# Graph network on one core: where one layer's scatters are issued, and how node stages, turns and recurrent steps are laid out

## The edit

Nine of the 101 turns of scatters leave the attention layer. `k.spare = (1, 1, 1, 1, 3, 2)` says where they go: one turn each to the end of the harmonic layer, to the score projection, to the tables and to the end of the maxima, three to the output stage and two to the networks. The tiles a_inner and their semaphores belong to the whole program now.

```
+def load_inner(k, sp, i, q, first=False):
+    c = i * Q + q
+    if not first:
+        sp.wait_ge(k.scattered[q], i * (16 * U))
+    sp.dma_start(k.inner[q][:, :, 0:EH], k.hid_dram[...]).then_inc(k.inner_in[q], 16)
+    sp.dma_start(k.inner[q][:, :, EH:EROW], k.tail_dram[...]).then_inc(k.inner_in[q], 16)
+def scatter_inner(k, pool, i):
+    for q in range(Q):
+        pool.wait_ge(k.inner_in[q], i * 32 + 32)
+        pool.sem_inc(k.scattering, 1)
+        for u in range(U):
+            to = k.inner[q][:, u, E_TO:E_TO + 1].bitcast(I32)
+            k.nc.gpsimd.indirect_dma_start(k.fine_rows, ..., k.inner[q][:, u, :], None).then_inc(k.scattered[q], 16)
...
 # attention_layer, SP: nine times eleven turns, ten of them with loads for scatters; AWAY = 9, SPAN = 11, EARLY = 4
+            with sp.Fori(0, AWAY) as b:
+                for x in range(SPAN - 1):
+                    turn(b * SPAN + x, b * (SPAN - 1) + (x + EARLY))
+                turn(b * SPAN + (SPAN - 1))
+            for i in range(AWAY * SPAN, k.TURNS):
+                turn(i, i - AWAY + EARLY)
 # attention_layer, POOL
-            each_turn(pool, 0, k.TURNS, turn)
-            for q in range(Q):
-                pool.wait_ge(scattered[q], k.TURNS * (16 * U))
+            each_turn(pool, EARLY, k.TURNS - LATE, lambda i: scatter_inner(k, pool, i))
```

In the harmonic layer ACT copies h_turned ahead of the one-hots of its chunk:

```
             for q in range(Q):
                 c = i * Q + q
+                act.wait_ge(flipped, c + 1)
+                nc.scalar.activation(turned[q % 2][0:D, :], turned_ps[:, :], ACT.Copy).then_inc(flat, 1)
                 act.wait_ge(free, c + 1)
                 one_hot_away(k, s, c, hot[q], near)
-                act.wait_ge(flipped, c + 1)
-                nc.scalar.activation(turned[q % 2][0:D, :], turned_ps[:, :], ACT.Copy).then_inc(flat, 1)
                 act.wait_ge(near, c + 1)
                 one_hot_of(k, hot[q]).then_inc(made, 1)
```

```
-                for done, at in ((k.first_keys_in, slice(0, k.AHEAD)), (k.keys_in, slice(k.AHEAD, k.NT))):
-                    sp.dma_start(k.key_words[:, at, :], keys[:, at, 0:4]).then_inc(done, 16)
+                sp.dma_start(k.key_words[:, 0:k.AHEAD, :], keys[:, 0:k.AHEAD, 0:4]).then_inc(k.first_keys_in, 16)
 # attention_maxima, ACT, first
+                act.dma_start(k.key_words[:, k.AHEAD:k.NT, :], keys[:, k.AHEAD:k.NT, 0:4]).then_inc(k.keys_in, 16)
```

The recurrent layer: the state is k.H itself, with no copy made of it; PE turns it and ACT copies it at the head of each step into one long tile; at the end of a step ACT rectifies the first group, POOL the other six:

```
 # POOL, behind its last gather of a step
+                pool.wait_ge(added, (r + 1) * IG + 1)
+                pool.sem_inc(started, 1)
+                for g in range(1, k.NG):
+                    at = slice(g * G, (g + 1) * G)
+                    g_.tensor_scalar(flat_rows[:, at, :, :], by_block[:, at, :, :], k.conv_b[:, 0:1], 0.0, ALU.add, ALU.max).then_inc(r_rest, 1)
 # ACT, head of a step
+                for g in range(k.NG):
+                    act.wait_ge(r_turned, r * k.NG + (g + 1))
+                    a_.activation(flat[D:W, g * G * P:(g + 1) * G * P], turned_ps[g % 2][0:D, :], ACT.Copy).then_inc(r_flat, 1)
 # ACT, end of a step
-                flatten(0)
+                a_.activation(flat_rows[:, 0:G, :, :], by_block[:, 0:G, :, :], ACT.Relu, bias=k.conv_b[:, 0:1]).then_inc(r_first, 1)
                 for g in range(k.NG):
-                    if g + 1 < k.NG:
-                        if g >= 1:
-                            act.wait_ge(r_done, r * k.NG + g)
-                        flatten(g + 1)
                     squash(g)
```

More of the change, by code:

```diff
@@ L1948, in ago, with outer_at, turns_between @@
             return (i, q - n) if q >= n else (i - 1, q - n + Q)
+        def outer_at(x):
+            at = len(units[0][1]) * D if [x] == pieces[-1][1:] else 0
+            return slice(at, at + len(units[x][1]) * D)
+        def turns_between(engine, s, first, turn, piece, later=0):
+            at = first
+            for n, inside in enumerate(pieces if s == 0 else ()):
+                end = (n + 1) * PIECE + later
+                each_turn(engine, at, end, turn)
+                for x in inside:
+                    piece(x, inside[-1])
+                at = end
+            each_turn(engine, at, k.TURNS, turn)
         @block.sync
@@ L2044, in _ @@
                 turn(0, opening=True)
-                each_turn(dve, 1, k.TURNS, turn)
+                turns_between(dve, s, 1, turn, take, later=1)
                 gate(s, end, Q - 1)
```

492 lines of the change are left out of this document (296 added, 196 removed).

## The program it belongs to

```
x = x + harmonic(relu(norm(x)), edge_attr_3)       # gathered rows times 16 spherical harmonics, summed per node, @ W + b
x = x + attention(relu(norm(x)))                   # 4 heads, softmax over each node's edges, mean of heads + bias
x = x + gated(relu(norm(x)), edge_attr_32)         # h1 = net1(x), h2 = net2(x); sum of sigmoid(edge) * h2[neighbour], both directions
x = x + recurrent(relu(norm(x)), edge_attr_32)     # below
# recurrent:
h = out = relu(n @ lin0_w.T + lin0_b)
w_e = (relu(e @ en1_w.T + en1_b) @ en2_w.T + en2_b).reshape(-1, 32, 32)
for _ in range(6):
    agg = segment_sum(einsum('ei,eio->eo', out[src], w_e), dst) + conv_bias
    h = out = gru_cell(relu(agg), h)
```

## Where the time went without the edit

| | |
|---|---|
| runs, us | 27464.16 median of 3 (27460.13 to 27521.31) |
| profiled execution, us | 27476.8, its span 27475.0 |
| granted TensorE clock, mean | 0.743 of full speed |
| instructions in the trace | 550610 |
| busy, share of the span | PE 62%, DVE 49%, ACT 37%, POOL 73% |
| DMA | 2078.16 MB in 3124509 packets, mean 76 GB/s |

### Its profile

One profiled execution on the slowest core, in us unless ns is written; L12 is line 12 of the kernel. 1 busy time (PEld: TensorE's weight loads), 2 busy tenths in 40 slices (PEclk: granted clock), 3 DMA queues, 4 the chain that ended last, 5 costly groups with the idle time before them and its releaser, 6 DMA issues. The chain is left out here.

```text
span 27475.0 us, 550610 instructions
## 1 busy us (share of the span) xinstructions
PE 16950.8 (62%) x127548; PEld 14089.8 (51%) x127549; DVE 13569.5 (49%) x35418; ACT 10252.3 (37%) x24621; POOL 19970.1 (73%) x21441
## 2 busy tenths in 40 slices
PE   1010625887777776433333577777777777778777
PEld 0000304775223776333333577677677677677677
DVE  8202335887998555122222455455455455455455
ACT  0000003554333444333333344444444444444444
POOL 4777777775776776677777677777777777777776
PEclk6555655555999666555555799899899899899899
DMA  3113126888112443111211222222222222222222
GB/s 124 29 48 96 27 36 176 258 257 163 29 29 40 125 125 105 23 26 26 26 26 26 53 69 69 66 69 69 66 69 69 66 69 69 66 69 67 68 69 65
DMA packets 3124509, 2078.16 MB, mean 76 GB/s; under 512 B 2037027, under 2 KB 2626117, under 8 KB 3116263
## 3 DMA queue, kind: packets, MB, share of 16 engines
q1 hardware_dynamic: 2077064, 1025.08, 16.0%
q0 software_dynamic: 736448, 837.95, 12.7%
q10 hardware_dynamic: 309664, 203.36, 2.4%
HBM read 1645.31 MB, written 419.35 MB: 75 GB/s over the span
## 5 line engine op out<-in xcount | busy, mean ns | idle before, releaser
L2183 POOL DMA_INDIRECT e_got<-round_table,e_ring x9384 | 8970.4, 956 | 3137.2 <-issue 3002.4
L2434 DVE SCALAR_TENSOR_TENSOR e_spread<-e_ring,e_nodes,e_got 128x128 f32 x18816 | 5526.6, 353 | 5656.7 <-SPq L2149 3054.9
L2316 PE MATMUL e_outer_ps<-e_ring,e_spread 128*128 x37632 | 5697.1, 299 | 2837.8 <-DVE e_spread L2434 2770.6
L2316 PEld LDWEIGHTS e_outer_ps<-e_ring,e_spread 128*128 128x128 f32 x37632 | 5023.9, 208 | 3387.3 <-issue 3385.2
L2211 ACT ACTIVATE e_outer<-e_outer_ps 128x516 f32<-128x516 f32 x4704 | 2828.4, 601 | 6573.9 <-PE e_outer_ps L2316 6497.2
L1129 POOL DMA_INDIRECT g_got<-second_table,g_index x3232 | 3081.3, 953 | 931.6 <-issue 742.6
L1996 PE MATMUL g_sums<-g_load,g_hot 128*128 128x64 f32 x6464 | 1567.1, 424 | 2561.6 <-DVEq L2028 2539.7
L2327 PE MATMUL e_turn_ps<-ident,e_outer 128*128 128x128 f32 x18816 | 3043.0, 288 | 0.0
L1996 PEld LDWEIGHTS g_sums<-g_load,g_hot 128*128 128x128 f32 x6464 | 1438.9, 328 | 2689.8 <-issue 2667.4
L2222 ACT ACTIVATE e_turned<-e_turn_ps 128x512 f32<-128x512 f32 x4704 | 2785.4, 592 | 76.4 <-PE e_turn_ps L2327 67.1
L2327 PEld LDWEIGHTS e_turn_ps<-ident,e_outer 128*128 128x128 f32 x18816 | 2414.0, 151 | 0.4
(11 more groups left out here) (426 smaller groups left out, 23573.8 us busy)
## 6 DMA issues: line engine op xcount, KB each, us to landing
e_ring<-edges_by_node SPq DMA_DIRECT2D x2346, 272.0 KB
e_got<-round_table,e_ring POOLq DMA_INDIRECT x9384
edge_hidden<-h_hidden ACTq DMA_DIRECT2D x404, 256.0 KB, 4.0
a_inner<-edge_hidden SPq DMA_DIRECT2D x404, 256.0 KB
g_got<-second_table,g_index POOLq DMA_INDIRECT x3232, 2.3
edges_by_dst<-pad ACTq DMA_DIRECT2D x16, 2020.0 KB, 36.5
edges_by_src<-pad ACTq DMA_DIRECT2D x16, 2020.0 KB, 50.5
f_big<-edges_by_dst SPq DMA_DIRECT2D x16, 2020.0 KB
```

The costliest lines, as they stand in the source:

```text
L2183: g_.indirect_dma_start(got[:, u, :], None, k.round_table, bass.IndirectOffsetOnAxis(ap=index, axis=0)).then_inc(landed[q], 16)
L2316: last = t_.matmul(outer_ps[:, to:to + FULL], spread[n % 4][:, x, :], ring[:, bass.ds(at[x], 1), 0:FULL].rearrange("p a f -> p (a f)"), st ...
L2434: last = v.scalar_tensor_tensor(spread[n % 4][:, x, :].rearrange("p (j i) -> p j i", j=NEAR), ends.unsqueeze(2).to_broadcast(wide), nodes[ ...
```

## Measured

Faster: a run takes 1.6% less time than it did.

| | before | after |
|---|---|---|
| runs, us | 27,462.15 median of 4 (27,458.3 to 27,521.31) | 27,028.5 median of 4 (27,020.97 to 27,033.69) |
| ratio | | 0.9837, 95% interval 0.982 to 0.9854 |
| span of the profiled execution, us | 27,475.0 | 27,028.8 |

The account below looks back on a forecast made before the run. GpSimd, busy 73% of the span, nearly all with indirect DMAs, was taken as the limit; gains lie where it waits, idles or issues movable scatters. Terms sum to -474 us: 27,003 profiled, 26,990 median, range 26,890 to 27,150.

Parts of the forecast that it names:

- Harmonic layer: Harmonic layer: copy first ends PE's 359.3 us wait; POOL's wait caused by DVE goes, -110, between 0 and -160.
- Rival (a): Harmonic layer keeps its pace, as DVE and landings replace ACT as the limit; time 27,100; chance 0.12.
- Attention: Attention layer: nine of 101 scatter turns issued elsewhere, -183, and no wait for last landings, -4; bounds 0 and -187.
- Rival (b): Attention becomes bound by compute at the old 5.07 us a chunk; time up to 27,173; chance 0.10.
- Recurrent steps: Step ends: start of the squash chain about 1.5 us nearer in each of six steps, POOL relus about 1.5 us; -9.
- rival (e): Recurrent steps: 36 POOL relus in the chain make it slower than before, 27,616 at 20 us apiece; chance 0.03.
- The cover for the transposes at the head: Recurrent steps: seven transposes end about 17386, before PE's first product at 17388.48; cover 2 us thin, +12 if gone.
- Placing: Placing stage: two fills go to ACT, three clears among the masks, out of 19.7 us standing alone; -15 (-12 to -18).
- Tables and maxima: Key words' second part leaves the near table's queue: score projection and tables -47; its transfers beside the maxima's gathers +20.
- rival (c): Maxima: the key words hold the gathers up for all of their 130 us; time 27,100; chance 0.08.
- Output, networks, linear projection: Output bound by three scatter turns, -26; only second network stays in networks, -72; linear projection through four banks, -32.
- rival (d): Output stage mainly: DVE work stalls the moved scatters; +41, time 27,031; chance 0.08.

Follow-up runs that it names:

- The old order alone: Changed kernel with ScalarE (ACT) making the harmonic layer's one-hots ahead of the copy h_turned again, as before the change; 27,201.83 us.
- 90 turns: Changed kernel with ScalarE doing all rectifications and three scatter turns instead of one at the end of the maxima; 27,017.64 us, attention 1826.6 us.
- ScalarE's relus: Changed kernel with the six rectifications of a step's end moved from POOL to ScalarE, two groups ahead of its squashes; 27,018.95 us.
- the three repairs: Changed kernel with all rectifications on ScalarE, unread TensorE transposes at step ends, and placing's two fills as GpSimd copies; 26,994.54 us, ratio 0.9817.

## Looking back

### Why the prediction was right or wrong

The forecast missed the median by 38.5 us, with the sign, the mechanism of the large terms and the range right. That the sum came so close is in part luck: what the harmonic layer gave beyond its term (34 us) covers what dearer scatters cost, which the text did not foresee (17 in the first sort, 16 in attention). Two bases of the text, 91 for the output and 128.5 for the networks, stand in no row of it; the earlier trace rows has 97.6 and 130.4, the table above 92.7 and 129.7. By its own steps:

*Harmonic layer (-110, measured -144).* Mechanism right, size off. The idle time before h_got fell by 155.0 us: DVE's part by 94, landings rose by 12, and "issue" fell by 71 (461.0 to 390.3). The step that failed was to take "issue" in the earlier trace rows as a fixed cost: part of it was wait that the profile could not assign, and went with ACT's order. The old order alone brings 65 of the 71 back (455.2). The spare turn at the layer's end gave some 6 us back. Rival (a) is out.

*Attention (-187, measured -167).* Nine turns left as expected, at 20.26 us each 182. The rest is the scatter's price: 92 turns x 16 x 11 ns = 16 us. The text took 962 ns as given. Rival (b) is out: 90 turns go faster still.

*Sorts (0, measured +17 and +3).* Not foreseen; by destination it is the same price, 1563 x 11 ns = 17 us, and it went with POOL's relus. Sorting by source scarcely felt it.

*Recurrent steps (-9, measured +6).* Two sizes were wrong. The relu was put at 1.5 us from a copy of 224 numbers; it takes 3.25, more than the 2.6 of a group. This is rival (e) in small, and one of the text's own signs of being wrong. And the text moved the transposes away from the products without asking what else they did: they had filled PE's time, and the products now run at half the clock. The cover for the transposes at the head held: the step's first product comes 12.8 us behind its first gather, as before (12.7). The five pauses and the end of the last step are 22 us longer in sum; the stage shows only +6 because its 9384 gathers took 16 us less in this execution (8954.0 us against 8970.4 in the earlier trace rows), and why is open.

*Placing (-15, measured -6 beside +4 for the loads).* The scan starts 6.5 us earlier, 94.86 against 101.36, though the masks began 4.7 us later; the clears among the masks keep some 6.6 us of the 19.7. "Nothing in this stage waits" for the padding was the false sentence: the tile blocks' store does, 5 us.

*Tables and maxima (-47 and +20, measured -39 and +8).* Right together (-27 and -31). The gathers' wait for landings did not grow (58.5 against 60.3 us), although the key words take 119.4 us beside them; rival (c) is out. The Trainium skill's rule in "DMA: Bandwidth & Descriptors" (section "Issuing engines are not separate DMA queues") grants another queue issue time only, and calls that usually small. Here it was the larger part: 90.85 us of standing in SP's queue, against 10 us for the shared transfers.

*Output, networks, linear projection (-26, -72, -32).* Measured -19, -71, -34. Some 4.6 of the output's missing 7 us are scatters that take longer beside DVE's work: the 48 take 51.07 us, where 48 times 969 ns are 46.5. POOL's and DVE's timeline in the normalisation:

```profile
10595.46 2.35 POOL L1382 DMA_INDIRECT edges_by_node<-a_inner  x1 [0.30 <-issue]
```

```profile
10595.18 1.79 DVE L134 TENSOR_TENSOR H<-X,ln_small 128x1568 f32<-128x1568 f32 x1
```

That is rival (d), in small: with ScalarE's relus edges_by_node still takes 1573.7 us against 1554.5, 19 us for all moved scatters, where the rival priced 41. The largest part is not in the output, where the rival put most of its price, but at the end of the maxima: beside DVE's scans four scatters take 3.06 to 3.26 us, some 9 us too much. In the changed kernel:

```profile
8642.22 3.26 POOL L1382 DMA_INDIRECT edges_by_node<-a_inner  x1 [0.30 <-issue]
```

```profile
8637.60 14.21 DVE L1594 TENSOR_TENSOR_SCAN key_words<-m_same,m_best 128x1616 f32<-128x1616 f32 x4
```

Not all DVE work did it: most of the 28 us of DVE in the output stage left the scatters alone.

### What to carry to other kernels

When work leaves an engine's chain, ask what that work did by the way (here PE's transposes kept its clock up) and which limit stands right behind the one removed: of two limits of 3.25 and 2.98 us neither shows its price until both are gone. A place for work is not found by an engine's idle share but by the two ends of the idle stretch: one turn fitted into the end of the maxima where three did not, and one into the opening of the steps at a price of 7 us. And "issue" before an instruction is no constant: compare it with the same instruction where nothing waits.

### What was not expected of the hardware

A single TENSOR_SCALAR on POOL, 32 x 1 numbers, executed after all else, raises the median scatter of the program from 958 ns to between 967 and 969, of which the run itself may have added up to 4; the copies that POOL got in the three repairs did not, and gathers stay at 944 to 947 ns but for one table's 952 in that run. Why is open: nothing tried here separates the instruction from the wait and semaphore step that came with it, the program's size, its code or its libraries.

PE, fed back to back with products of 65 rows for 21 us, ran at 1.2 GHz all that time (0.50, first pause of the run with ScalarE's relus), and in the two pauses that it entered at 2.4 GHz it fell to 1.2 during the second group; with transposes of the identity between the same products the stretch's mean clock was 0.90 of full speed (2.4 GHz).
